# First block's k kept position-major, its softmax maximum from partial maxima spread by two products

### What is the reference?

```python
x = x + block0(group_norm(x)); x = x + block1(group_norm(x))

def block0(f):
    f = chan_ln(f, g_norm)                          # layer norm over the 128 channels
    q, k, v = (depthwise3x3(conv1x1(f, w1), dw) for each of q, k, v)
    # 8 heads of 16 channels, n = 256 positions of an image
    q = softmax(q, over the 16 channels of a head) * 16 ** -0.5
    k = softmax(k, over the 256 positions of an image)
    ctx = einsum('bnd,bne->bde', k, v)
    out = silu(einsum('bnd,bde->bne', q, ctx))
    return chan_ln(conv1x1(out, out_w), g_out)
# block1: 1x1 qkv, a depthwise 5x5 and a grouped 1x1 on it, linear attention with relu,
# a 1x1 projection and a batch norm with stored statistics
```

### What does the change do?

k stays position-major. While the k sets are drained, VectorE also reduces each half set over the row's columns into `kmax_y` (16 reductions of 128x256). After set 19 two transposes bring these to the free axis, VectorE finishes the maximum (`k_maxima`) and multiplies it into masked rows; after set 21 two products with a 0/1 matrix (`same_image`) spread the maxima over the partitions, and ScalarE copies them to `kmax`. GpSimd subtracts `kmax` from k for pairs 0 to 3, VectorE for pairs 4 to 7, and ScalarE does the exp in place, with no bias. `context` reads k from `cpos` directly; its values have a column of ones, so that the sums of the softmax come out of the same product, in one of two banks by turns. The transposes of k, `k_max`, `k_back` and `k_out` go. Names of semaphores are left out of the diff.

```diff
@@ -53,6 +53,9 @@
 SET_BANKS = 0, 6, 2, 4
 K_FREE = 17
 K_AT = 20
+KMAX_AT = 19
+KMAX_BACK = 21
+POOL_SUBS = 4
 HD0 = 16
 HD1 = 8
 NH1 = C // HD1
@@ -123,6 +126,10 @@
         mask_c = sb("mask_c", [P, CG])
         row_edge = sb("row_edge", [P, 2])
         mask_b = sb("mask_b", [P, 2])
+        two_rows = sb("two_rows", [P, P // 2])
+        same_image = sb("same_image", [P, P // 2, 2])
+        kmax_y = sb("kmax_y", [P, 2 * P])
+        kmax_c = sb("kmax_c", [P, 2, CG])
         vecs = sb("vecs", [P, 6])
         bn_inv = sb("bn_inv", [P, 1])
         bn_bias = sb("bn_bias", [P, 1])
@@ -140,7 +147,6 @@
         ln_s = sb("ln_s", [P, 2, XL])
         ln_b = sb("ln_b", [P, 2, XL])
         kneg = sb("kneg", [P, B])
-        ksum = sb("ksum", [P, B])
         krec = sb("krec", [P, B])
         qmax = sb("qmax", [P, NQ, PAIRS * XL, 2])
         qsum = sb("qsum", [P, NQ, PAIRS * XL, 2])
@@ -148,6 +154,8 @@

         rings = sb("rings", [P, 5, 2, PC])
         ring_a, ring_b, ring_c, ring_d, ring_e = (rings[:, n] for n in range(5))
+        kmax = rings[:, 0].rearrange("p s n -> p (s n)").rearrange("p (i c) -> p i c", i=PAIRS)
+        kmax_rows = rings[:, 2].rearrange("p s n -> p (s n)")

         staging = rings[:, 3:5].rearrange("p r s n -> p (r s n)")
         wst = [staging[:, n * C:(n + 1) * C] for n in range(10)]
@@ -302,6 +312,15 @@
         def quad(n):
             return slice(QC * n, QC * (n + 1))

+        def shifted_k(i):
+
+            k = cpos[1][:, i]
+            return k, k, kmax[:, i].unsqueeze(1).broadcast_to([P, XL, C])
+
+        def ctx_sums(i):
+
+            return bank[2 + i % 2][:, 0:2 * (QC + 1)].rearrange("p (b c) -> p b c", b=2)
+
         def heads_q(n):

             return cpos[0][:, :, :, quad(n)].rearrange("p i x (h d) -> p (i x) h d", d=HD0)
@@ -576,6 +595,10 @@
                 i0, i1, _ = GN1[c]
                 gn_scale(2 + c, 2 * i0, 2 * (i1 - i0))

+            pool.wait_ge(s_kmo, 2)
+            for i in range(POOL_SUBS):
+                k, same, most = shifted_k(i)
+                g.tensor_tensor(out=k, in0=same, in1=most, op=ALU.subtract).then_inc(s_ksp, 1)
             pool.wait_ge(s_ce, NS)
             for step in range(PAIRS + 4):
                 if step < PAIRS:
@@ -731,27 +754,26 @@
                     a.activation(heads_q(m // 2), heads_q(m // 2), ACT.Exp).then_inc(s_qe, 1)


+            def k_maxima_out():
+
+                for h in range(2):
+                    act.wait_ge(s_kmb, h + 1)
+                    a.copy(kmax[:, :, h * C // 2:(h + 1) * C // 2].rearrange("p i (k c) -> p i k c", c=CG),
+                           bank[1 - h].rearrange("p (k i c) -> p i k c", k=CG, i=PAIRS)).then_inc(s_kmo, 1)
+
             def k_exp(i):
-                act.wait_ge(s_kn, i + 1)
-                if i >= 2:
-                    act.wait_ge(s_kt, i - 1)
-                for b in range(2):
-                    n = 2 * i + b
-                    last = a.activation(image(ring_a[:, i % 2, :], b), image(bank[0][:, :], b), ACT.Exp,
-                                        bias=kneg[:, n:n + 1], accum_out=ksum[:, n:n + 1])
-                last.then_inc(s_ke, 1)
+                if i < POOL_SUBS:
+                    act.wait_ge(s_ksp, i + 1)
+                else:
+                    act.wait_ge(s_ksv, i - POOL_SUBS + 1)
+                k = cpos[1][:, i]
+                a.activation(k, k, ACT.Exp).then_inc(s_ke, 1)

             def q_out(i):
                 act.wait_ge(s_kq, i + 1)
                 if i >= 3:
                     act.wait_ge(s_o, i - 2)
                 a.copy(q_slot(i), bank[1][:, :]).then_inc(s_qc, 1)
-
-            def k_out(i):
-                act.wait_ge(s_kt, i + 1)
-                if i >= 2:
-                    act.wait_ge(s_cx, i - 1)
-                a.copy(ring_c[:, i % 2, :], bank[2][:, :]).then_inc(s_kp, 1)

             def tanh(i):
                 act.wait_ge(s_o, i + 1)
@@ -770,9 +792,7 @@
             def xg1(i):
                 act.wait_ge(s_gn, 3 + [i < i1 for i0, i1, _ in GN1].index(True))

-                if i < 2:
-                    act.wait_ge(s_kt, PAIRS)
-                elif i >= 3:
+                if i >= 3:
                     act.wait_ge(s_qkv, 2 * (PAIRS + i - 2))
                     act.wait_ge(s_qp, i - 2)
                 for b in range(2):
@@ -824,17 +844,19 @@
                 act.wait_ge(s_ot, i + 1)
                 a.copy(half0[:, i, :], bank[7][:, :]).then_inc(s_half, 1)

-            k_exp(0)
-            for step in range(FRONT1 + PAIRS + 4):
+            k_maxima_out()
+            for i in range(POOL_SUBS):
+                k_exp(i)
+            for step in range(1, FRONT1 + PAIRS + 4):
                 if 0 <= step - 5 < PAIRS:
                     z_normed(step - 5)
                 if 0 <= step - 3 < PAIRS:
                     tanh(step - 3)
                 if 0 <= step - 1 < PAIRS:
-                    k_out(step - 1)
                     q_out(step - 1)
-                if 1 <= step < PAIRS:
-                    k_exp(step)
+                if step == 1:
+                    for i in range(POOL_SUBS, PAIRS):
+                        k_exp(i)
                 n = step - FRONT1
                 if 0 <= n - 4 < PAIRS:
                     half_out(n - 4)
@@ -907,8 +929,10 @@
             def small_masks():

                 v.tensor_reduce(mask_c[:, :], ident[:, :].rearrange("p (j o) -> p o j", o=CG), op=ALU.add, axis=AX.X)
+                v.tensor_reduce(two_rows[:, :], ident[:, :].rearrange("p (m b) -> p m b", b=2), op=ALU.add, axis=AX.X)
                 link(v.tensor_reduce(mask_b[:, :], ident[:, :].rearrange("p (h y b) -> p b h y", h=XH, b=2),
                                      op=ALU.add, axis=AX.XY))
+                v.tensor_copy(same_image[:, :, :], mask_b[:, :].unsqueeze(1).broadcast_to([P, P // 2, 2]))
                 for e in range(2):
                     last = v.tensor_reduce(row_edge[:, e:e + 1],
                                            ident[:, :].rearrange("p (g m) -> p g m", g=2)[:, :, 48 * e:48 * e + 16],
@@ -1016,6 +1040,10 @@
                                                frm[half(n % 2), x * B * HH:(x + 1) * B * HH])
                     else:
                         last = v.transpose(to[:, :, :, g * CG:(g + 1) * CG], frm[:, 0:B * HH])
+                    if TS <= n < 2 * TS:
+                        last = v.tensor_reduce(kmax_y[:, g * B:(g + 1) * B].rearrange("p (i b) -> p i b", b=2),
+                                               frm[:, 0:B * HH].rearrange("p (i y b) -> p i b y", i=PAIRS, b=2),
+                                               op=ALU.max, axis=AX.X)
                 last.then_inc(s_ce, 1)

             def q_max(n):
@@ -1028,11 +1056,15 @@
                 link(v.tensor_reduce(qsum[:, n], heads_q(n), op=ALU.add, axis=AX.X))
                 v.reciprocal(qsum[:, n], qsum[:, n]).then_inc(s_qr, 1)

-            def k_max(i):
-                dve.wait_ge(s_kx, i + 1)
-                v.tensor_reduce(kneg[:, 2 * i:2 * i + 2],
-                                bank[0][:, :].rearrange("p (n y b) -> p b n y", b=2, y=HH),
-                                op=ALU.max, axis=AX.XY, negate=True).then_inc(s_kn, 1)
+            def k_maxima():
+
+                dve.wait_ge(s_kmt, 1)
+                link(v.tensor_reduce(kmax_c[:, :, :], bank[0][:, 0:2 * P].rearrange("p (h x c) -> p h c x", h=2, c=CG),
+                                     op=ALU.max, axis=AX.X))
+                size = [P, 2, P // 2, CG]
+                v.tensor_tensor(kmax_rows.rearrange("p (h m c) -> p h m c", h=2, c=CG),
+                                kmax_c[:, :, :].unsqueeze(2).broadcast_to(size),
+                                two_rows[:, :].unsqueeze(1).unsqueeze(3).broadcast_to(size), ALU.mult).then_inc(s_kmm, 1)


             dve.wait_ge(s_r0, 16)
@@ -1043,20 +1075,23 @@
                 m = n - 9
                 if m >= 0 and m % 2 == 0 and m // 2 < NQ:
                     q_sum(m // 2)
-                if n == K_AT:
-                    k_max(0)
-
+                if n == KMAX_AT:
+                    k_maxima()
+
+            dve.wait_ge(s_kmo, 2)
+            for i in range(POOL_SUBS, PAIRS):
+                k, same, most = shifted_k(i)
+                v.tensor_tensor(k, same, most, ALU.subtract).then_inc(s_ksv, 1)

             def ctx_mask(i):

-                dve.wait_ge(s_ke, i + 1)
-                link(v.reciprocal(krec[:, 2 * i:2 * i + 2], ksum[:, 2 * i:2 * i + 2]))
                 dve.wait_ge(s_cx, i + 1)
+                link(v.reciprocal(krec[:, 2 * i:2 * i + 2], ctx_sums(i)[:, :, QC]))
                 if i >= 2:
                     dve.wait_ge(s_o, i - 1)
                 for b in range(2):
                     last = v.scalar_tensor_tensor(
-                        out=by_quarter(ctxm[:, i % 2, b, 0:C]), in0=over_quarters(bank[3][:, b * QC:(b + 1) * QC]),
+                        out=by_quarter(ctxm[:, i % 2, b, 0:C]), in0=over_quarters(ctx_sums(i)[:, b, 0:QC]),
```

(76 more changed lines are left out.)

### Where does the old version spend its time?

One profiled execution on the slowest core, in us unless ns is written; L12 is line 12 of the kernel. 1 busy time (PEld: TensorE's weight loads), 2 busy tenths in 40 slices (PEclk: granted clock), 3 DMA queues, 4 the chain that ended last, 5 costly groups with the idle time before them and its releaser, 6 DMA issues. The chain is left out here.

```text
span 280.5 us, 12239 instructions
## 1 busy us (share of the span) xinstructions
PE 245.6 (88%) x5253; PEld 190.2 (68%) x5253; DVE 189.1 (67%) x542; ACT 156.3 (56%) x381; POOL 112.2 (40%) x215
## 2 busy tenths in 40 slices
PE   0369999889999899996979989989899999899993
PEld 0255666577787787784756777757689999566761
DVE  5681777668997578998857655540205988867774
ACT  2167686697984478786483176333453347813320
POOL 8385244459586546736432153301121221343100
PEclk9999999999999999999999999999999999999999
DMA  7810097575100200000082814771445410002212
GB/s 215 178 37 23 0 211 181 125 168 127 33 5 18 60 4 2 0 4 2 4 184 45 202 30 99 167 190 33 123 130 153 142 40 4 2 2 78 77 54 95
DMA packets 18309, 22.77 MB, mean 81 GB/s; under 512 B 4416, under 2 KB 10560, under 8 KB 18256
## 3 DMA queue, kind: packets, MB, share of 16 engines
q1 hardware_dynamic: 16576, 21.42, 30.9%
q10 hardware_dynamic: 1680, 0.58, 1.0%
HBM read 5.64 MB, written 4.29 MB: 35 GB/s over the span
## 5 line engine op out<-in xcount | busy, mean ns | idle before, releaser
L1207 PE MATMUL bank<-cin,tband 64*32 64x240 f32 (+5 forms) x2632 | 81.3, 396 | 2.3 <-issue 1.6
L1207 PEld LDWEIGHTS bank<-cin,tband 64*32 64x32 f32 x2632 | 69.4, 106 | 12.7 <-issue 5.3
L689 ACT ACTIVATE tband<-tband,row_edge 128x96 f32<-128x96 f32 (+1 forms) x96 | 32.0, 395 | 20.7 <-POOL tband L519 19.9
L963 DVE STREAM_TRANSPOSE cin<-bank 128x768 f32<-128x768 f32 x32 | 31.1, 977 | 18.2 <-PE bank L1207 17.9
L1203 PE MATMUL bank<-ident,rings 128*128 128x128 f32 x192 | 32.6, 297 | 7.2 <-ACT rings L649 2.2
L1203 PEld LDWEIGHTS bank<-ident,rings 128*128 128x128 f32 x192 | 23.1, 150 | 21.9 <-issue 11.1
L1015 DVE STREAM_TRANSPOSE cpos<-bank 64x256 f32<-64x256 f32 x56 | 25.1, 448 | 15.7 <-PE bank L1207 14.9
L570 POOL TENSOR_SCALAR ring_v<-cpos,mask_b 128x512 f32<-128x512 f32 x30 | 20.8, 708 | 32.2 <-PE bank L1207 18.7
L519 POOL TENSOR_TENSOR tband<-taps,pw 128x160 f32<-128x160 f32 x24 | 10.6, 460 | 43.0 <-PE bank L1207 43.0
L639 ACT ACTIVATE rings<-bank,ln_b,ln_s 128x128 f32<-128x128 f32 x64 | 24.1, 460 | 6.4 <-POOL ln_b L490 6.4
L1207 PE MATMUL bank<-w0t,rings 128*32 128x192 f32 x512 | 25.9, 352 | 0.7 <-ACT rings L662 0.7
(11 more groups left out here) (128 smaller groups left out, 420.0 us busy)
## 6 DMA issues: line engine op xcount, KB each, us to landing
cin<-cin SPq DMA_DIRECT2D x32, 192.0 KB, 4.0
cin<-cin SPq DMA_DIRECT2D x34, 128.0 KB, 3.1
xin<-in_x_dram SPq DMA_DIRECT2D x4, 512.0 KB, 6.2
q_rows<-rings SPq DMA_DIRECT2D x16, 128.0 KB
out_dram<-rings SPq DMA_DIRECT2D x16, 128.0 KB, 1.7
cin<-cin SPq DMA_DIRECT2D x16, 64.0 KB, 2.0
cpos<-q_rows SPq DMA_DIRECT2D x4, 256.0 KB, 3.3
cpos<-q_rows SPq DMA_DIRECT2D x8, 128.0 KB, 3.6
```

The costliest lines, as they stand in the source:

```text
L689: last = a.activation(dst[:, :, 1 + e], dst[:, :, 0], ACT.Copy, scale=row_edge[:, e:e + 1])
L963: v.transpose(cin[:, :, 2 * n, i // 2, :, o:o + QN // 2], ps[:, :, 0:UC].rearrange("p l (s c) -> p s l c", c=CG)).then_inc(s_cin, 1)
L1207: return t_.matmul(dst, stationary, moving, start=start, stop=stop, skip_group_check=True)
```

### How fast was the old version?

| | before |
|---|---|
| time, median of 3 runs | 284.4 us (283.49 to 285.09) |
| span of the profiled execution | 280.5 us |
| TensorE matmul busy | 245.6 us (88%) |
| VectorE busy | 189.1 us (67%) |
| ScalarE busy | 156.3 us (56%) |
| GpSimd busy | 112.2 us (40%) |
| granted TensorE clock | 1.000 throughout |

### Faster or slower?

Run time went up by 3.5%.

The changed kernel takes 294.12 us (median of 4 runs, 293.36 to 295.17) against 284.53 us of the kernel before, run beside it. The ratio is 1.0348, with a 95% interval from 1.0309 to 1.0387: 9.6 us slower by the medians. The profiled execution has a span of 292.1 us and took 293.84 us.

The account below looks back on a forecast made before the run. VectorE was taken to bound the convolution while k's sets drain, a chain from silu to silu the attention steps. 4.4 + 1.6 + 1.0 + 0.3 = 7.3 us lost, about 0.4 given back: 291.3 us, range 287.5 to 294.0.

Parts of the forecast that it names:

- The convolution is paced by VectorE while k's sets are drained: Convolution, k sets: VectorE, busy 11.50 of 12.00 us, sets the pace; 16 added reductions cost 5.9 us, less perhaps 1.5 recovered.
- The two spreading products less the transposes that go: On TensorE: two added products of about 1.1 us each, 2.2 us less 0.6 for the transposes that go.
- The 1.2 us of the masked rows: VectorE between sets: the masked rows, 1,024 elements, cost about 1.2 us.
- The subtractions, 3.9 us: GpSimd before masking the first v: four pairs, some 3.9 us, all but about 1 overlapping the last two sets.
- The attention steps keep their length: Attention steps: removing k_max, transposes and ScalarE's copies relieves only engines that wait; length kept to within 0.1 us each.
- The first steps, 0.3 us for the later reciprocal less 0.4 given back: First steps: reciprocal after the context product, some 0.2 us for each of three, summed as 0.3; about 0.4 given back.

### Why was the prediction right in direction and too low in size?

The prediction was slower by about 7 us, 291.3 us with 294.0 as the upper bound; the kernel takes 294.12 us, 9.6 us above the kernel before, just outside the range. The main cause of the slowdown is two pieces of work put where nothing could hide them: 16 reductions on VectorE in the convolution stage (4.0 us), and eight subtractions on GpSimd and VectorE that hold up the first context product behind the convolution (3.9 us). With both left out the changed kernel was only 2.2 us above the kernel before (285.66 against 283.50 us, ratio 1.0065).

- **The convolution is paced by VectorE while k's sets are drained.** Right. The reductions put alone into the kernel before made that stretch go from 12.39 to 17.28 us, of which the eight v sets behind it gave back 0.89 us: 4.0 us, where 4.4 were forecast (0.37 us each; the trace has 0.39).
- **The two spreading products less the transposes that go, 1.6 us.** Right in size. They belong to the chain of the maxima (transposes, masked rows, products) between the last sets. The eight v sets took 8.95 us in the changed kernel and 7.48 us in the kernel before with the reductions put in, which lacks this chain: 1.47 us. The 1.2 us of the masked rows, which the prediction named and left out of its sum, are no separate loss beside this.
- **The subtractions, 3.9 us, "of which all but about 1 overlaps the last two sets".** This is the step that failed: where 1.0 us was put into the sum, the runs showed 3.9 us. Taking all subtractions out of the changed kernel brought the wait ahead of the first context product from 6.35 us to 2.49 us, the length that it had before. The overlap itself was right: GpSimd began at 97.81 us, and in the kernel without subtractions its first mask came 1.0 us after the last convolution product, which would be 100.7 us here; so 2.9 us of the work lay where nothing waited for it. The sizes were wrong, in two ways. First, GpSimd's subtraction of 512 elements was taken as half of a 1.93 us pass of 1,024 elements; it took 1.28 us. With VectorE's four left out, GpSimd's four took 4.97 us instead of 3.9, and the wait grew by 2.0 us instead of 1.0. Second, VectorE's subtractions of pairs 4 to 7 were put at nothing, and with them in, the wait grew by another 1.85 us: beside them GpSimd's last subtraction took 1.71 us instead of 1.28, and the two masks of the first pair's v 1.65 and 1.12 us instead of 0.69 each. These four are needed only by later pairs, and they lengthened what the first pair waited for.
- **The attention steps keep their length, "to within 0.1 us each".** Right for the full steps but the first: from one context product to the next they took 4.60, 4.65, 5.05 and 4.88 us against 4.80, 4.65, 5.05 and 4.87 before, though k_max, the transposes of k and ScalarE's copies and summed exps were gone from them (the first of the four gained 0.2 us). Silu, projection, moments, mask and silu set the step, and nothing that went was on that path.
- **The first steps, 0.3 us for the later reciprocal less 0.4 given back.** Wrong: the steps together lost 0.8 us. (The 0.3 is also only half of the three times 0.2 us that the prediction names just before.) The granted clock of TensorE fell, to 0.58 on average over the 3.6 us from the first context product to the second; the first one took 1.11 us instead of 0.67. Keeping TensorE busy with 32 idle transposes in the wait held the clock at 1.00 and gave, in a single execution, 34.87 us for the steps against 35.75 (34.95 before). A later reciprocal of 0.2 us is in the steps between the second and the fourth context product (4.26 us each against 4.10 and 4.04), but with the clock held the first step is 0.3 us shorter than before, so that it doesn't show in the sum.

Added up from the stages: 4.00 us for the reductions, 1.47 for the chain, 3.86 for the wait and 0.80 for the steps make 10.1 us, within the measured 8.8 to 11.0 us (the ratio's interval times 284.53). The same terms were forecast at 4.4, 1.6, 1.0 and -0.1 us.

The Trainium skill says in "SBUF — State Buffer", section "Who interferes with whom", that VectorE and GpSimd share a pair of ports, that a VectorE instruction with two SBUF inputs contends with a GpSimd instruction that reads SBUF, and that one with at most one SBUF input does not outside the two-port modes. The trace agrees on the subtractions, both inputs of which lie in SBUF: GpSimd's first mask took 1.65 us with VectorE's subtractions beside it and 0.69 us with them left out, and VectorE's slowest subtraction, 1.75 us, ran for the most part beside GpSimd's subtraction of 1.71 us.

### What carries over to other kernels?

Removing work pays only on the path that sets the step: a full attention step here lost 0.68 us of VectorE and two rounds of transposes and kept its length, because VectorE's new idle time lay beside the projection. Ask of every added instruction which stage it lands in, and look there for the engine that is already full (here VectorE, busy for 11.96 of 12.39 us before the change); work that reduces a total can move from a stage with slack into one without. When two engines share a piece of work to go faster, check that they don't slow each other, and don't let the half that is needed late run beside the half that is waited for.

### What did the runs show of the hardware that was not expected?

VectorE's work on data in SBUF slowed GpSimd's by more than a factor of two: GpSimd's 128x512 mask went from 0.69 us, with VectorE's subtractions left out, to 1.65 us beside them. VectorE's own 128x512 subtractions ranged from 0.68 to 1.75 us, all of them beside GpSimd; no run has them alone.

TensorE's granted clock fell from its upper level of 2.4 GHz to the lower one of 1.2 GHz: after 1.03 us of work in 6.32 us the mean grant was 0.58 over the next 3.59 us. It also fell in the kernel without subtractions, where TensorE was busy 2.48 of 4.00 us around the first context product (mean grant 0.87 in these), but not in the kernel before with the reductions, whose k transposes still ran and whose mean grant was 1.000. That the removed transposes had kept the clock up fits all of this and was not isolated.

The Trainium skill, "TensorE: Matmul & The Clock Gate", section "What's actually happening", puts it that the throttled state is the default and activity releases it. The run with idle transposes in the wait agrees: 4.53 us of work in 6.37 us, and a grant of 1.00.

The first eight convolution sets, the same code in every kernel, took 13.17 to 15.80 us. TensorE pauses inside a set, with nothing in the profile that it waits for, as here in the profile of the changed kernel; what causes the pauses stays open.

```profile
70.88 3.78 PE L1240 MATMUL bank<-cin,tband 64*32 64x240 f32 x126 [1.47 <-issue]
```

A difference of 2 us between two single profiles of this kernel is therefore no finding. Where the reductions make VectorE the pace, the stages behind repeat: 17.28 to 17.29 us for the k sets in five kernels, and 8.95 to 8.96 us for the v sets in the four of them that have the chain of the maxima. Without the reductions they don't: the v sets took 9.82 us in one kernel and 11.12 us in the other, and why is open. The subtractions, in which the two differ, changed nothing there in the kernels with the reductions (8.95 against 8.96 us).
